# A transformer layer with a routed expert layer: context normalized on chip, projection and gate reordered, expert blocks of 384 rows, down weights cast as they are gathered

## The edit

- The softmax sums are turned by eight small float32 matmuls into a column tile, inverted by VectorE, spread over 64 partitions by eight more matmuls against a float32 identity, and multiplied with the context on VectorE. These are two more tiles per pair in the rotation PA, PB, PC. The DRAM tensors ud and rcd are gone; the scaled context is stored once.
- The output projection stores y; `x + ga * y` moves from there to the down part of the feed-forward net.
- The gate of a tile is computed one product later than before. The first tiles of the projection stage are interleaved otherwise, and four buffers instead of two take the modulation weights.
- The copy of xs_init moves from the projection stage to the feed-forward net.
- Expert blocks have 384 rows instead of 512, so there are 18 instead of 15.
- Only the up weights (64 pieces) are cast ahead of time; the down pieces are gathered from the float32 input, and the DMA casts them.

The diff, cut:

```diff
@@ -21,7 +21,8 @@
 OWN = 2048
 NT = 8
 NE = 8
-TB = 512
+TB = 384
+NS = TB // 128
 NBLK = (2 * OWN - NE) // TB + NE
 NSLOT = NBLK * TB
...
@@ -86,10 +87,10 @@
         PVC[_h] = _x + 1
 PVC[NSTEP] = NSTEP
 W_AT = {pend(P) + 5: P for P in range(NPAIR)}
-RC_AT = {pend(8 * (u + 1) + 1) + 6: u for u in range(3)}
 U_AT = {}
-for _P in range(NPAIR - 1):
+for _P in range(NPAIR - 2):
     U_AT[min(g for g in range(NSTEP + 1) if PVC[g] >= pend(_P))] = _P
+
 
 
 
@@ -103,14 +104,12 @@
             TILES.append(("turn", _P))
         if _g == pend(_P) + 3:
             TILES.append(("spread", _P))
-TILES.append(("turn", NPAIR - 1))
-TILES.append(("spread", NPAIR - 1))
-
-
-def context_of(P):
-
-    u, i = divmod(P, 8)
-    return [8 * (u - 1) + 2 * (i - 3), 8 * (u - 1) + 2 * (i - 3) + 1] if u > 0 and 3 <= i < 7 else []
+        if _P < NPAIR - 2 and _g == min(g for g in U_AT if U_AT[g] == _P) + 1:
+            TILES.append(("sums", _P))
+        if _P < NPAIR - 2 and _g == min(g for g in U_AT if U_AT[g] == _P) + 3:
+            TILES.append(("inverse", _P))
+for _kind, _P in (("turn", 31), ("spread", 31), ("sums", 30), ("inverse", 30), ("sums", 31), ("inverse", 31)):
+    TILES.append((_kind, _P))
 
...
@@ -396,10 +391,6 @@
                     e.wait_ge(s.p_oo, r + 1)
                     e.dma_start(out=dst.ap()[4 * c:4 * c + 4, 1, :, 512 * j:512 * (j + 1)],
                                 in_=STG[:, r % 2, 1, :]).then_inc(ko[r % 2], 16)
-            if j >= 4:
-                n = NSLOT // 4
-                e.dma_start(out=xs.ap()[n * (j - 4):n * (j - 3), :],
-                            in_=dr["xs_init"].ap()[n * (j - 4):n * (j - 3), :]).then_inc(s.xi, 16)
 
 
...
 
         def store_context(P):
-            e.wait_ge(s.a_u, 2 * P + 2)
-            e.dma_start(out=ud.ap()[P], in_=U[0:65, P % 2, :]).then_inc(ust[P % 2], 16)
-
-        def load_sums(u):
-
-            for i_, v_ in landed(8 * (u + 1), 2):
-                e.wait_ge(ust[i_], v_)
-            e.dma_start(out=DT[:, :, :],
-                        in_=ud.ap()[8 * u:8 * u + 8, 64, :].rearrange("i (p c) -> p i c", c=8)).then_inc(s.dld, 16)
-
-        def store_inverse(u):
-            e.wait_ge(s.v_rc, u + 1)
-            e.dma_start(out=rcd.ap()[u].rearrange("i (p c) -> p i c", c=8), in_=DTR[:, :, :]).then_inc(s.rst, 16)
-
-        def load_context(q):
-
-            e.wait_ge(s.rst, 16 * (q // 8 + 1))
-            if q >= 2:
-                e.wait_ge(s.p_ct, q - 1)
-            e.dma_start(out=UL[:, q % 2, :], in_=ud.ap()[q, 0:64, :].rearrange("d (h t) -> h d t", h=2)).then_inc(ul[q % 2], 16)
-            for par in range(2):
-                e.dma_start(out=RBL[64 * par:64 * (par + 1), q % 2, :],
-                            in_=rcd.ap()[q // 8, q % 8:q % 8 + 1, 512 * par:512 * (par + 1)].to_broadcast(
-                                [64, 512])).then_inc(ul[q % 2], 16)
-
-        def store_scaled(q):
-            e.wait_ge(s.p_ct, q + 1)
-            e.dma_start(out=ctd.ap()[q % 8, :, :, 512 * (q // 8):512 * (q // 8 + 1)].rearrange("h d t -> (h d) t"),
-                        in_=CTS[:, q % 2, :]).then_inc(cts[q % 2], 16)
+            u, hp = P // 8, P % 8
+            e.wait_ge(s.v_ct, P + 1)
+            e.dma_start(out=ctd.ap()[u].rearrange("(h d) c t -> d c h t", h=2)[:, hp, :, :],
+                        in_=CTS[0:64, P % 2, :].rearrange("p (h t) -> p h t", h=2)).then_inc(cts[P % 2], 16)
 
         for P in range(NPAIR):
             if P + 2 < NPAIR:
                 load_kq(P + 2)
-            if P > 8 and P % 8 == 1:
-                load_sums(P // 8 - 1)
-            if P > 8 and P % 8 == 2:
-                store_inverse(P // 8 - 1)
-            if P > 0:
-                store_context(P - 1)
-            for q in context_of(P):
-                load_context(q)
-            for q in context_of(P - 1) if P > 0 else []:
-                store_scaled(q)
+            if P > 1:
+                store_context(P - 2)
 
 
         def load_ct(u):
             for i_, v_ in landed(8 * (u + 1), 2):
                 e.wait_ge(cts[i_], v_)
-            e.dma_start(out=CT[:, :, 512 * u:512 * (u + 1)],
-                        in_=ctd.ap()[:, :, :, 512 * u:512 * (u + 1)].rearrange("c h d t -> (h d) c t")).then_inc(ctl[u], 16)
+            e.dma_start(out=CT[:, :, 512 * u:512 * (u + 1)], in_=ctd.ap()[u]).then_inc(ctl[u], 16)
+
+        def load_h(t):
+            e.dma_start(out=HW[:, t % 4, :], in_=hd.ap()[128 * t:128 * (t + 1), :]).then_inc(hw[t % 4], 16)
...
             e.wait_ge(hs[i_], v_)
+        for t in range(4):
+            load_h(t)
         for u in range(3):
             load_ct(u)
+        e.wait_ge(s.t_pv, NSTEP)
+        e.dma_start(out=N2B[:, :], in_=dr["n2w"].ap().to_broadcast([128, 1024])).then_inc(s.gab, 16)
+        store_context(NPAIR - 2)
+        store_context(NPAIR - 1)
+        load_ct(3)
+        for t in range(16):
+            e.wait_ge(s.v_y, t + 1)
+            e.dma_start(out=yd.ap()[128 * t:128 * (t + 1), :], in_=HW[:, t % 4, :]).then_inc(yst[t % 4], 16)
+            if 2 <= t < 14:
+
+                e.wait_ge(s.v_h2, t - 1)
+                e.wait_ge(yst[(t - 2) % 4], nth(t - 2, 4))
+                load_h(t + 2)
         for i_, v_ in landed(8, 2):
             e.wait_ge(mo[i_], v_)
-        e.wait_ge(s.t_s, NSTEP)
-        e.dma_start(out=GAB[:, :], in_=modb.ap()[0]).then_inc(s.gab, 16)
...
-        e.dma_start(out=CBB[:, :], in_=modb.ap()[2]).then_inc(s.cb2, 16)
-        e.dma_start(out=SBB[:, :], in_=modb.ap()[1]).then_inc(s.cb2, 16)
-
-
-        for i_, v_ in landed(16, 2):
-            e.wait_ge(ax[i_], v_)
+
+
+        for i_, v_ in landed(16, 4):
+            e.wait_ge(yst[i_], v_)
         for t in range(17):
             if t == 8:
                 e.wait_ge(s.h2s, 16)
@@ -525,8 +475,16 @@
                 e.dma_start(out=H2T[:, :, :], in_=h2d.ap()).then_inc(s.h2l, 16)
             if t < 16:
                 if t >= 2:
-                    e.wait_ge(s.v_x1, t - 1)
-                e.dma_start(out=AT[:, t % 2, :], in_=ad.ap()[128 * t:128 * (t + 1), :]).then_inc(al[t % 2], 16)
+                    e.wait_ge(s.v_xg, 2 * (t - 1))
+                e.dma_start(out=YT[:, t % 2, :], in_=yd.ap()[128 * t:128 * (t + 1), :]).then_inc(yl[t % 2], 16)
+                if t >= 1:
+                    e.wait_ge(s.v_x1, t)
+                e.dma_start(out=XR[:, :], in_=dr["x_own"].ap()[128 * t:128 * (t + 1), :]).then_inc(xr[0], 16)
+            if 2 <= t < 6:
+
+                n = NSLOT // 4
+                e.dma_start(out=xs.ap()[n * (t - 2):n * (t - 1), :],
+                            in_=dr["xs_init"].ap()[n * (t - 2):n * (t - 1), :]).then_inc(s.xi, 16)
             if t >= 1:
                 q = t - 1
...
+                e.wait_ge(cast[i % 4], nth(i - 4, 4))
+            r0 = 128 * (12 * (i // 8) + i % 8)
             e.dma_start(out=wbf.ap()[128 * i:128 * (i + 1), :].rearrange("r (a c) -> (r a) c", c=2048),
-                        in_=dr["wexp"].ap()[128 * i:128 * (i + 1), :].rearrange(
-                            "r (a c) -> (r a) c", c=2048)).then_inc(cast[i % 2], 16)
+                        in_=dr["wexp"].ap()[r0:r0 + 128, :].rearrange(
+                            "r (a c) -> (r a) c", c=2048)).then_inc(cast[i % 4], 16)
 
         ncast = 0
         for j in range(NT):
             for loc in range(groups_of(j)):
-                if j < 3 and loc in (7, 10):
-                    load_wmod(6 + 2 * j + (0 if loc == 7 else 1))
-                if j >= 4 and loc in (5, 7):
+                if j < 2 and loc in (7, 10):
+                    load_wmod(8 + 2 * j + (0 if loc == 7 else 1))
+                if j >= 4 and loc in (2, 6):
                     cast_experts(ncast)
                     ncast += 1
                 if loc >= 4:
...
-        def scale_context(q):
-            e.wait_ge(ul[q % 2], 48 * (q // 2 + 1))
-            if q >= 2:
-                e.wait_ge(cts[q % 2], nth(q - 2, 2))
-            e.tensor_mul(CTS[:, q % 2, :], UL[:, q % 2, :], RBL[:, q % 2, :]).then_inc(s.p_ct, 1)
-
         e.wait_ge(s.a_v, 64)
         for P in range(NPAIR):
             weigh_values(P)
-            for q in context_of(P):
-                scale_context(q)
-            for i in range(min(P // 8 + 1, 3)):
+            for i in range((1, 1, 2, 3)[P // 8]):
                 cast_experts(ncast)
                 ncast += 1
...
-        e.wait_ge(s.gab, 32)
-        for t in range(16):
-            e.wait_ge(s.v_y, t + 1)
-            if t >= 2:
-                e.wait_ge(s.p_a, t - 1)
-            e.tensor_mul(TMP[:, t % 2, :], HW[:, t % 2, :], GAB[:, :]).then_inc(s.p_tm, 1)
-            e.wait_ge(s.p_tm, t + 1)
-            e.wait_ge(xw[t % 2], nth(t, 2))
-            e.tensor_add(XW[:, t % 2, :], XW[:, t % 2, :], TMP[:, t % 2, :]).then_inc(s.p_a, 1)
-            if t < 8:
-                scale_context(24 + t)
-
-
-        e.wait_ge(s.p_a, 16)
+
         e.wait_ge(s.v_h2, 16)
         e.wait_ge(s.t_tw, 16)
         e.wait_ge(s.a_sq, 48)
```

(188 more changed lines are left out.)

178 lines of the change are left out of this document (83 added, 95 removed).

## The computation

```python
mod = (silu(c) @ wmod).reshape(4, 6, 1, -1)          # sa, ca, ga, sb, cb, gb
h = layernorm(x) * (1 + ca) + sa                     # x: (4, 4096, 1024)
# _L0_attn_ref(h, ...)
hn = rms_norm(h, norm1_w)
q, k, v = hn @ wq.T, hn @ wk.T, hn @ wv.T            # 16 heads of 64, rope on q and k
probs = softmax(causal(q @ k.T / 8))
y = h + (probs @ v) @ wo.T
h2 = rms_norm(y, norm2_w)
y = y + (silu(h2 @ w1.T) * (h2 @ w3.T)) @ w2.T       # w1, w3: 4096 x 1024
x = x + ga * y
h = layernorm(x) * (1 + cb) + sb
# _L0_ffn_ref(h, ...): 8 experts, top 2
logits = h @ Wg.T + bg
w = softmax(top2(logits))
for e in range(8):                                   # Wup: 1024 x 4096, Wdown: 2048 x 1024
    u, g = split(h @ Wup[e])
    y += comb[..., e] * ((silu(g) * u) @ Wdown[e])
x = x + gb * y
```

## Baseline

| | before |
|---|---|
| median of 3 runs | 4158.24 us |
| the profiled execution | 4135.62 us |
| its span (slowest core) | 4134.1 us |
| TensorE busy | 3097.1 us (75%) |
| VectorE busy | 1475.8 us (36%) |
| ScalarE busy | 1199.0 us (29%) |
| GpSimd busy | 893.8 us (22%) |
| moved by DMA | 585.29 MB |
| software queue, share of 16 engines | 45.8% |
| hardware queue, share of 16 engines | 16.0% |

### Its profile

The page is one execution under the profiler, slowest core; times in us unless marked ns, Lnnn a source line. Parts: engine busy times, 40 slices in busy tenths (PEclk is TensorE's granted clock), DMA queues, the critical chain, the costliest instruction groups (busy, mean ns, idle before and its releaser), DMA issues.

```text
span 4134.1 us, 44240 instructions; the slowest of 8 cores (4081.8 to 4134.1 us)
## 1 busy us (share of the span) xinstructions
PE 3097.1 (75%) x14511; PEld 1322.1 (32%) x14738; DVE 1475.8 (36%) x1979; ACT 1199.0 (29%) x1656; POOL 893.8 (22%) x842
## 2 busy tenths in 40 slices
PE   1787537764666775337977899736999999999998
PEld 0333212221211222113433344313444444444443
DVE  2667415655667884112113212321222222122221
ACT  1444315655657784112110111001111111111110
POOL 1465221122122132233110000022221112211120
PEclk7998765666778888668988999868999999999999
DMA  9674775669478568538981483129666666665651
GB/s 160 151 175 103 152 136 117 114 133 133 89 139 135 108 128 124 172 118 193 146 142 56 97 117 56 68 90 300 166 178 209 179 182 168 176 211 176 182 153 31
DMA packets 158253, 585.29 MB, mean 142 GB/s; under 512 B 24752, under 2 KB 63664, under 8 KB 130896
## 3 DMA queue, kind: packets, MB, share of 16 engines
q0 software_dynamic: 67184, 392.44, 45.8%
q1 hardware_dynamic: 90848, 190.00, 16.0%
HBM read 649.35 MB, written 213.31 MB: 209 GB/s over the span
## 4 chain that ended last, share of the span: by engine, by line
PE 53%; DMA 16%; issue 7%; DVE 7%; ACT 7%; SPq 5%; POOL 5%; DVEq 0%; ACTq 0%; another core or an unknown queue 0%; POOLq 0%
PE PA L985 10%; PE PB L985 10%; PE PC L1001 10%; PE PC L944 6%; PE PA L928 4%; PE PB L928 4%; ACT PR L1109 4%; PE PD L846 3%; DVE NM L1305 3%; DMA W<-w 3%; SPq L448 2%; DMA TAB<-rope 2%; DMA RBL<-rcd 2%; DMA DT<-ud 2%; DMA ctd<-CTS 1%
## 5 line engine op out<-in xcount | busy, mean ns | idle before, releaser
L846 PE MATMUL PD<-PR,VW 128*65 128x512 bf16 (+3 forms) x1280 | 414.5, 417 | 196.1 <-ACT U L1091 100.2
L985 PE MATMUL PA<-XT,RING 128*128 128x512 bf16 x1888 | 433.4, 380 | 3.4 <-ACT XT L1158 1.7
L985 PE MATMUL PB<-XT,RING 128*128 128x512 bf16 x1876 | 431.7, 379 | 2.3
L1001 PE MATMUL PC<-RING,HE 128*128 128x512 bf16 x1875 | 412.3, 379 | 5.0 <-DVE HE L1535 1.8
L701 POOL DMA_INDIRECT RING<-wbf,WIDX x180 | 170.6, 948 | 617.4 <-PE PB L985 556.2
L1168 ACT ACTIVATE SL<-PA 128x512 bf16<-128x512 f32 x120 | 71.6, 597 | 722.6 <-PE PA L985 722.6
L1305 DVE TENSOR_REDUCE NM<-PA 128x1 f32<-128x1024 f32 (+2 forms) x220 | 235.4, 1070 | 109.3 <-PE PA L832 59.8
L1305 DVE TENSOR_REDUCE NM<-PB 128x1 f32<-128x1024 f32 (+3 forms) x216 | 227.7, 1054 | 115.5 <-PE PB L832 63.9
L944 PE MATMUL PC<-W,HID 128*128 128x512 bf16 x999 | 248.2, 409 | 24.6 <-DMA W<-w 20.8
L985 PEld LDWEIGHTS PA<-XT,RING 128*128 128x128 bf16 x1920 | 188.1, 98 | 229.1 <-issue 3.8
L985 PEld LDWEIGHTS PB<-XT,RING 128*128 128x128 bf16 x1920 | 187.9, 98 | 226.5
(11 more groups left out here) (205 smaller groups left out, 3323.7 us busy)
## 6 DMA issues: line engine op xcount, KB each, us to landing
wbf<-wexp POOLq DMA_DIRECT2D x96, 1024.0 KB, 14.2
W<-w POOLq DMA_DIRECT2D x80, 512.0 KB, 9.7
xs<-xs_init SPq DMA_DIRECT2D x4, 3870.0 KB, 30.8
XSB<-xs SPq DMA_DIRECT2D x15, 1032.0 KB, 7.0
WM<-wmod POOLq DMA_DIRECT2D x12, 1024.0 KB, 16.2
ud<-U SPq DMA_DIRECT2D x32, 260.0 KB
X<-x_own SPq DMA_DIRECT2D x16, 512.0 KB, 8.2
hd<-HN SPq DMA_DIRECT2D x16, 512.0 KB, 7.5
```

The costliest lines, as they stand in the source:

```text
L846: q = e.matmul(PD[0:65, 512 * par + w0:512 * (par + 1)], VW[:, P % 2, half, j, 65 * par:65 * (par + 1)], PR[:, x % NPR, par, w0:512], star ...
L985: q = e.matmul((PA, PB)[n % 2][:, 512 * half:512 * (half + 1)], RING[:, slot, c0:c0 + 128], XT[:, b % 2, k, :], start=(k == 0), stop=(k == 7))
L1001: q = e.matmul(PC[:, 512 * n:512 * (n + 1)], HE[:, f, 128 * t:128 * (t + 1)], RING[:, slot, c0:c0 + 512], start=(f == 0), stop=(f == 15))
```

## A guess before measuring

No single engine was taken to bound the kernel: TensorE idles a quarter of the span in waits, and is busy throughout only in the experts. Terms sum to -455 us, giving 3703 us; predicted 3700 us, 3580 to 3840 us 8 times in 10.

## On the chip

The kernel now needs 8.4% less time.

The kernel became faster: over ten runs of each, the ratio of the times is 0.9159 (95% interval 0.9123 to 0.9195). Eight of the ten runs of the kernel after took 3794.16 to 3832.34 us, against 4150.79 to 4166.58 us for five of before; the other runs of both, in which the cores of one die or both ran at a lower granted clock, are left out of the ratio. The profiled execution took 3801.13 us, its span is 3799.3 us. The prediction was 3700 us.

A forecast was written before the change was run, and what follows sets the result against it.

The forecast's parts named there:

- attention: Attention stage: waits for U and VW, 195 us together, mostly go; normalization adds some 4 us in each of 32 pairs; net -60 us.
- The experts: Expert stage: 18 blocks of 384 rows at 68 us, some stalls included, replace 1306 us for 15 blocks; -80 us.
- Output projection: Output projection: 132.1 us behind H are the round trip and its in-order queue; stage from 295 to about 140 us, -150 us.
- Projections: Projection stage: table loads behind the xs_init copy, 25.82 us about three times, and part of the HB wait go; -60 us.
- Feed-forward: Feed-forward net with routing: -30 us in the first up half and -75 us from the gate's wait, -105 us forecast.
- first up half: Feed-forward net: DMA at 0.95 for 260 us; without casts this half runs like TensorE's work, -30 us.
- the gate's wait: Feed-forward net: TensorE's wait of 78.3 us for the gate goes, -75 us.
- casting gathers of 17 us each: Experts: casts at two and a half times the estimate make experts 1890 us, kernel about 4370 us; chance of slower 0.02.

## Looking back

### Why the prediction was right in direction and too large

**What made the kernel faster.** The time came inside the stated range of 3580 to 3840 us. The measured outcome, 335 us less in the span of the profiled execution, comes from four stages: 136 us from the output projection, 120 us from the experts, 86 us from the feed-forward net and routing, 84 us from the projections. Against them stand 90 us lost in attention. The largest part shown by a run of its own is the block of 384 rows: with 512 rows put back alone the expert stage took 1323.3 us in place of 1191.3 us, 132 us more, and TensorE was busy for 126 of them, since 15 blocks of 512 rows are 7680 rows and 18 of 384 are 6912. The output projection has no run of its own. The traces show that its tiles had followed one another at 19 to 20 us, through a load of the inverses (8.5 us), two GpSimd operations (2.35 us each) and a store (3 us) in one in-order queue, and that after the change two tiles take about 9.6 us, with no transfer in the chain between them. TensorE's wait for the normalized rows fell from 132.1 to 20.1 us.

**The step that failed: attention.** The prediction took 195 us of TensorE's waits as mostly gone (100.2 us for U, the context that ScalarE copies out, and 94.5 us for VW, the weighted values that GpSimd makes), added back 4 us a pair or 128 us for the normalization on chip, and came to -60 us, so it counted on a gain of some 188 us. Attention went from 1058.8 to 1149.1 us, +90 us. Both terms were mis-sized.

- The cost: with the whole normalization left out the stage took 954.5 us, so it costs 194.6 us, 6.1 us a pair and not 4. The sixteen float32 matmuls of a pair hold TensorE for 6.5 us on average (208.5 us in 32 pairs; 7.15 us at the lower level of the clock) in two blocks, during which no scores are made. Leaving out seven of eight shortened the stage by 140 us; with the spread in bf16 alone its block fell from 3.58 to 1.06 us and the stage by 52 us. The product on VectorE is on the path in full: done twice, it added 41 us. The estimate had no row under it: no trace of the kernel before has a float32 matmul.
- The gain: the removed round trip, with the fewer casts of expert weights in this stage, was worth 104 us (1058.8 to 954.5 us) and not 188 us. Of the wait for U one piece of 42.0 us was the round trip: VectorE waited 38.6 us for a load of softmax sums that took 43.4 us, and everything behind it ran dry. That piece went. The other 58.2 us, in 19 pieces, were put down to the DRAM store as well, and such waits stayed: 74.1 us in 26 pieces of at most 3.8 us, and 73.4 us in 27 even with the normalization left out. By the program, the next pair's first product must wait until ScalarE has copied the last context out of the one tile PD, whatever becomes of it then. The wait for VW, 94.5 us, did go (2.3 us are left), but GpSimd had also waited 182.2 us for casts in this stage and waits for none now; how much of it was the round trip and how much the casts is open.

**The experts: the stalls didn't come.** The prediction had 65 us of TensorE a block and 64 us of DMA, and allowed 3 us of stalls: -80 us. The stage gained 119.8 us. It takes 66.2 us a block (1191.3 / 18), and the DMA engines are busy 0.98 of the steady part, as worked out. But no wait of TensorE for a gather is in the trace of the slowest core, and with gathers that don't cast the stage wasn't shorter (1212 us on the slowest core, 7 us more in the median of the eight). A likely reason, not tested: the ring of 16 slots, of which a block uses 12, lets a gather go out about a block ahead of its use.

**The others.** Output projection: -150 forecast, from a stage of 295 us, and -135.9 measured; the stage was 225 us long, and the forecast had counted 62 us of the end of attention with it. From the last value product to the first up product it went from 270 to 131 us, -140 us. Projections: -60 forecast, -83.8 measured. TensorE's wait for the normalized input fell from 132.4 to 92.6 us, that ahead of the first scores from 46.2 to 23.1 us; a table load in the chain of waits went from 25.8 us to between 10.2 and 13.3 us, and TensorE's clock there rose from 0.82 to 0.89 at the same busy time (347 us). Feed-forward: -105 forecast, -85.6 measured. Its first up half, forecast at -30 for the casts that went, came to -32.5 us (273.2 to 240.7 us). The rest was to give 75 us and gave 53: the gate's wait fell from 78.3 to 14.8 us as forecast, but the copy of xs_init (the rows with which the expert blocks start), which now lies among the loads that the down products' sums need, by the traces brought 38.2 us of new waits of the down products. The prediction had counted what the copy freed and not what it would hold up where it went.

The whole miss is 120 us of 455: 150 us too much hoped for in attention, 14 us in the output projection and 19 us in the feed-forward net, against 40 us and 24 us too little in the experts and in the projections. The four stages beside attention came near their 395 us in part by luck, as these misses offset each other; without the 64 us that experts and projections gave beyond their forecast, the time would have ended above the stated range. That the time would end far above, by casting gathers of 17 us each, was refuted: eighteen blocks with four of them each ran at TensorE's pace.

### What to carry to other kernels

Price a small float32 matmul by its own row or by some three and a half times its bf16 one (3.58 us against 1.06 us for eight), and put the price on the path when the engine is in order and another engine is fed by it: two blocks of them, 6.5 us a pair, and a product cost attention more (195 us) than the DRAM round trip and the casts together had cost it (104 us). By the traces, the round trip had also held the output projection (136 us), which kept the exchange from being a loss. Before a wait is counted as removable, split it into its pieces and follow the longest back: here the many pieces of about 3 us were the handover of one buffer and stayed, and the single piece of 42 us was a load that another in-order engine stood behind, and it went. A transfer moved off one in-order queue's critical place needs a place where nothing behind it is awaited.

### What the runs showed that was not expected

- A float32 matmul of 128 columns shows as two records and takes 0.448 us (3.58 us for eight, granted clock 0.53, the 1.2 GHz level), against 0.13 us for the bf16 one (1.06 us for eight, granted clock 0.50). With one column only, and 128 columns of float32 weights, it is as long (3.57 us for eight).
- A gather that casts costs the DMA engines what it reads and not what it writes. In 1000 us of the expert stage the profile shows 238 GB/s at a share of 0.98 with casting gathers and 225 GB/s at 0.73 without, but its megabytes per gather are nearly the same (238 for 186, 225 for 180), so it counts the bf16 that is written. The 63 casting gathers among the 186 read 66 MB more than that (1.05 MB each). With them it is 304 GB/s at 0.98: an estimate of 310 GB/s at full share, against 308 GB/s without casts (225 at 0.73), and 310 GB/s with blocks of 512 rows (186 GB/s and 46 more at 0.75).
- A DMA share of 0.98 held for 1000 us without one wait of the slowest core's TensorE for weights.
- Work on VectorE counted in full (1.28 us for each added product of 1.22 us) in a stage in which it is busy only 709 of 1149 us.
